# Two float32r parts instead of three bf16 parts in a two-layer attention kernel, with score and maxima matmuls on separate row tiles

**Profiler page.** The page is one execution under the profiler, slowest core; times in us unless marked ns, Lnnn a source line. Parts: engine busy times, 40 slices in busy tenths (PEclk is TensorE's granted clock), DMA queues, the critical chain, the costliest instruction groups (busy, mean ns, idle before and its releaser), DMA issues.

```text
span 671.0 us, 14234 instructions
## 1 busy us (share of the span) xinstructions
PE 569.9 (85%) x5186; PEld 238.5 (36%) x5186; DVE 486.8 (73%) x1652; ACT 399.0 (59%) x913; POOL 247.0 (37%) x424
## 2 busy tenths in 40 slices
PE   4003799799999999999689999999679999999975
PEld 2001333233333443443223443443223444334334
DVE  3672988688888877878558877778558878888213
ACT  3010167467677668667456668668456667676851
POOL 6253484122212245585302245585302233212123
PEclk9555989799999999999979999999979999999995
DMA  8421222010101001120201011130201011100001
GB/s 178 122 96 72 61 61 72 28 47 2 46 10 40 14 34 33 47 80 30 82 13 71 13 62 33 62 91 26 82 18 71 10 64 34 68 8 2 3 1 31
DMA packets 17845, 32.15 MB, mean 48 GB/s; under 512 B 1744, under 2 KB 12656, under 8 KB 16048
## 3 DMA queue, kind: packets, MB, share of 16 engines
q1 hardware_dynamic: 16992, 30.41, 14.1%
q10 hardware_dynamic: 784, 0.84, 0.6%
HBM read 19.32 MB, written 7.34 MB: 40 GB/s over the span
## 4 chain that ended last, share of the span: by engine, by line
PE 69%; DMA 11%; DVE 8%; ACT 7%; SPq 2%; issue 2%; POOL 1%; ACTq 0%; DVEq 0%
PE bank L951 23%; PE bank L998 20%; PE bank L1006 15%; DMA qg<-top_partsT 5%; ACT probs L668 4%; PE bank L878 3%; PE bank L929 2%; DVE masked L848 2%; PE bank L872 2%; DMA rot<-rot 2%; PE bank L914 2%; DMA kg<-scratch_k 2%; DVE top_lo L853 2%; DMA scratch_q<-qk_parts 1%; ACT xn L595 1%
## 5 line engine op out<-in xcount | busy, mean ns | idle before, releaser
L668 ACT ACTIVATE probs<-bank 128x512 f32<-128x512 f32 (+3 forms) x768 | 337.8, 491 | 178.7 <-PE bank L998 176.1
L848 DVE CUSTOM_DVE_ANT_0 masked<-bank,causal 128x256 bf16<-128x256 f32 (+3 forms) x512 | 228.4, 485 | 99.5 <-PE bank L1006 97.8
L1006 PE MATMUL bank<-kg,qg 125*128 125x512 bf16 (+3 forms) x768 | 247.0, 335 | 48.9 <-DMA kg<-scratch_k 44.3
L998 PE MATMUL bank<-qg,kg 128*128 128x512 bf16 (+3 forms) x768 | 244.8, 334 | 27.5 <-DMA qg<-top_partsT 24.1
L951 PE MATMUL bank<-probs,vg 128*32 128x256 f32 (+3 forms) x3072 | 204.8, 339 | 3.4 <-ACT ctxT L638 1.1
L561 POOL TENSOR_SCALAR_AFFINE_SELECT probs<-probs 128x512 f32<-128x512 f32 x128 | 81.3, 635 | 289.6 <-ACT probs L668 289.6
L853 DVE TENSOR_REDUCE top_lo<-bank 128x1 f32<-128x512 f32 x256 | 163.5, 683 | 28.9 <-PE bank L1006 28.8
L998 PEld LDWEIGHTS bank<-qg,kg 128*128 128x128 bf16 x768 | 72.3, 98 | 166.3 <-ACT probs L668 105.9
L1006 PEld LDWEIGHTS bank<-kg,qg 125*128 125x128 bf16 x768 | 76.0, 99 | 90.4 <-issue 48.8
L951 PEld LDWEIGHTS bank<-probs,vg 128*32 128x32 f32 x3072 | 60.7, 108 | 126.6 <-issue 96.8
L848 DVE DVE_READ_ACCUMULATOR2_ANT top<- 128x1 f32 x512 | 41.6, 81 | 0.0
(11 more groups left out here) (65 smaller groups left out, 364.6 us busy)
## 6 DMA issues: line engine op xcount, KB each, us to landing
qg<-scratch_q SPq DMA_DIRECT2D x16, 576.0 KB
kg<-scratch_k SPq DMA_DIRECT2D x24, 192.0 KB
rot<-rot SPq DMA_DIRECT2D x32, 128.0 KB, 2.4
scratch_k<-qk_parts SPq DMA_DIRECT2D x8, 384.0 KB, 2.6
scratch_q<-qk_parts SPq DMA_DIRECT2D x8, 384.0 KB, 2.8
turn<-in_tables SPq DMA_DIRECT2D x4, 512.0 KB
qg<-top_partsT SPq DMA_DIRECT2D x128, 3.0 KB
kg<-scratch_k SPq DMA_DIRECT2D x24, 48.0 KB
```

The lines of the kernel that those rows point to most:

```text
L668: nc.scalar.activation(probs[u % P_RING][:, j, 0:width(t)], bank[score_bank(e)[0]][:, 0:width(t)], ACT.Exp, scale=SCALE).then_inc(exp_done, 1)
L848: nc.vector.tensor_tensor_reduce(masked[:, m % M_RING, 0:w], bank[MAX_BANK + m % M_RING][:, 0:w], causal[:, CHUNK - w:CHUNK], 1.0, LOWEST, ...
L998: nc.tensor.matmul(bank[sbank][:, 0:w], kg[k][:, jk, P * kt:P * (kt + 1)], qg[k][:, j, q0:q0 + w], start=True, stop=True).then_inc(scores, 1)
L1006: nc.tensor.matmul(bank[MAX_BANK + m % M_RING][:, 0:mw], qg[k1][0:MAX_ROW, j, P * T:P * (T + 1)], kg[k1][0:MAX_ROW, jk, key:key + mw], sta ...
```

**Old kernel.**

| | before |
|---|---|
| time, median of 3 runs | 674.29 us (672.6 to 677.66) |
| span of the profiled execution | 671.0 us |
| TensorE busy | 569.9 us (85%), 5186 matmul instructions |
| VectorE busy | 486.8 us (73%) |
| ScalarE busy | 399.0 us (59%) |
| GpSimd busy | 247.0 us (37%) |
| DMA | 32.15 MB, mean 48 GB/s |
| score matmuls (L998) | x768, 244.8 us |
| maxima matmuls (L1006) | x768, 247.0 us |
| value products (L951) | x3072 instructions, 204.8 us |

**Reference program.**

```python
x = x + attn_a(layernorm(x)); x = x + ffn(layernorm(x))
x = x + attn_b(layernorm(x)); x = x + ffn(layernorm(x))
# in both attentions:
scores = jnp.einsum('bhqd,bhkd->bhqk', q, k) / jnp.sqrt(jnp.float32(HD))
scores = jnp.where(causal[None, None], scores, -jnp.inf)
attn = jax.nn.softmax(scores, axis=-1)
ctx = jnp.einsum('bhqk,bhkd->bhqd', attn, v)
# ffn: w = clip(round(w / scale), -8, 7) * scale
y = jnp.einsum('bsd,df->bsf', x, w) + bias
lora = jnp.einsum('bsr,rf->bsf', jnp.einsum('bsd,dr->bsr', x, a), b)
```

**Patch.**

- Queries, keys and maxima are split into two float32r parts instead of three bf16 parts (4 instead of 2 bytes an element): 32 rows of part pairs and 2 maxima rows instead of 72 and 3.
- The operands of the score matmuls lie in partitions 0 to 33 of the tiles, those of the maxima matmuls once more in partitions 64 to 97. Each group is loaded twice, for maxima and for scores, into 2 instead of 3 buffers.
- The value products of a step are issued once, after its last head, at the step's full width.
- The split of the maxima has two instead of four GpSimd operations; their transposes are float32 and 128 columns wide; one DMA instead of four sends their rows.
- In the head, and where the second layer is prepared, one rounding and one subtraction fall out per part that is gone; the buffers of ctxT, xn, turn and probs get smaller.

```diff
-PARTS = 3
+
+
+
+PARTS = 2
 ROWS = PARTS * PARTS * HEAD
 
 
-ALL_ROWS = P
-MAX_ROW = ALL_ROWS - PARTS
+MAX_ROW = ROWS
+S_ROWS = slice(0, ROWS + PARTS)
+M_AT = 64
+M_ROWS = slice(M_AT, M_AT + ROWS + PARTS)
...
 BUFS = 3
+QK_BUFS = 2
 S_RING = 2
 M_RING = 3
-P_RING = 4
+P_RING = 3
...
-        qk_parts = sb("qk_parts", [P, 2, 2, PARTS, CHUNK], BF16)
+        qk_parts = sb("qk_parts", [P, 2, 2, PARTS, CHUNK], F32R)
...
-        qg = [sb(f"qg{k}", [ALL_ROWS, J, SEQ], BF16) for k in range(BUFS)]
-        kg = [sb(f"kg{k}", [ALL_ROWS, J, SEQ], BF16) for k in range(BUFS)]
+        qg = [sb(f"qg{k}", [P, J, SEQ], F32R) for k in range(QK_BUFS)]
+        kg = [sb(f"kg{k}", [P, J, SEQ], F32R) for k in range(QK_BUFS)]
...
-        top_parts = [sb(f"top_parts{c}", [P, CT, J, PARTS], BF16) for c in range(2)]
-        top_partsT = [sb(f"top_partsT{c}", [J * PARTS, CHUNK], BF16) for c in range(2)]
+        top_parts = [sb(f"top_parts{c}", [P, TOPS * (CT - 1) + P], F32R) for c in range(2)]
+        top_partsT = [sb(f"top_partsT{c}", [TOPS, CHUNK], F32R) for c in range(2)]
         probs = [sb(f"probs{k}", [P, J, CHUNK]) for k in range(P_RING)]
-        ctxT = [sb(f"ctxT{c}", [P, CHUNK]) for c in range(2)]
+        ctxT = sb("ctxT", [P, CHUNK])
...
         def rest_of_part0(eng, ns, l, i, s):
-            h = half_of_rot(l, i)
             eng.wait_ge(part0[s], prepared(l, i))
-            ns.tensor_tensor(rot[:, h, s, 1, :], rot[:, h, s, 0, :], part(s, 0, l, i), ALU.subtract).then_inc(left0[s], 1)
-
-        def rest_of_part1(eng, ns, l, i, s):
-            h = half_of_rot(l, i)
-            eng.wait_ge(part1[s], prepared(l, i))
-            ns.tensor_tensor(part(s, 2, l, i), rot[:, h, s, 1, :], part(s, 1, l, i), ALU.subtract).then_inc(part2[s], 1)
+            ns.tensor_tensor(part(s, 1, l, i), rot[:, half_of_rot(l, i), s, 0, :], part(s, 0, l, i).bitcast(F32),
+                             ALU.subtract).then_inc(part1[s], 1)
...
+            def load(G, at, loaded):
+                l, b, g, n = group(G)
+                k = G % QK_BUFS
                 heads = slice(J * g, J * (g + 1))
                 q_rows = scratch[l][0][b, :, :, heads, :].rearrange("a d h n -> (a d) (h n)")
-                sp.dma_start(qg[k][0:ROWS, :, :].rearrange("p h n -> p (h n)"),
-                             q_rows.unsqueeze(0).to_broadcast([PARTS, PARTS * HEAD, J * SEQ])).then_inc(group_in[k], 16)
+                sp.dma_start(qg[k][at:at + ROWS, :, :].rearrange("p h n -> p (h n)").bitcast(F32),
+                             q_rows.unsqueeze(0).to_broadcast([PARTS, PARTS * HEAD, J * SEQ])).then_inc(loaded[k], 16)
 
                 nj = 1 if l == 0 else J
                 for r in range(PARTS):
                     k_rows = scratch[l][1][b, r, :, J * g:J * g + nj, :].rearrange("d h n -> d (h n)")
-                    at = r * PARTS * HEAD
-                    sp.dma_start(kg[k][at:at + PARTS * HEAD, 0:nj, :].rearrange("p h n -> p (h n)"),
-                                 k_rows.unsqueeze(0).to_broadcast([PARTS, HEAD, nj * SEQ])).then_inc(group_in[k], 16)
+                    rows = slice(at + r * PARTS * HEAD, at + (r + 1) * PARTS * HEAD)
+                    sp.dma_start(kg[k][rows, 0:nj, :].rearrange("p h n -> p (h n)").bitcast(F32),
+                                 k_rows.unsqueeze(0).to_broadcast([PARTS, HEAD, nj * SEQ])).then_inc(loaded[k], 16)
+
+            def load_for_maxima(G):
+
+                l, b, g, n = group(G)
+                sp.wait_ge(spilled, 16 * 2 * (CHUNKS * l + PER_BATCH * (b + 1)))
+                if G >= QK_BUFS:
+                    sp.wait_ge(max_scores, PER * (G - QK_BUFS + 1))
+                load(G, M_AT, maxima_in)
+
+            def load_for_scores(G):
+
+
+                if G >= QK_BUFS:
+                    sp.wait_ge(scores, PER * (G - QK_BUFS + 1))
+                load(G, 0, scores_in)
...
             def send_max_rows(G, c):
 
                 sp.wait_ge(partsT_done, halves(G, c))
-                for j in range(J):
-                    sp.dma_start(qg[G % BUFS][MAX_ROW:ALL_ROWS, j, CHUNK * c:CHUNK * (c + 1)],
-                                 top_partsT[c][PARTS * j:PARTS * (j + 1), :]).then_inc(max_rows[c], 16)
+                sp.dma_start(qg[G % QK_BUFS][MAX_ROW:MAX_ROW + PARTS, :, CHUNK * c:CHUNK * (c + 1)].bitcast(F32),
+                             top_partsT[c][:, :].bitcast(F32)).then_inc(max_rows[c], 16)
...
-            load(0)
-            load(1)
+            load_for_maxima(0)
+            load_for_scores(0)
+            load_for_maxima(1)
...
+                    if t == 4 and 0 <= N < GROUPS - 1:
+                        load_for_scores(N + 1)
                     if t == 8 and 0 <= N < GROUPS - 2:
-                        load(N + 2)
+                        load_for_maxima(N + 2)
...
-                steps = 3 * (halves(G, c) - 1)
+                parts = top_parts[c][:, 0:TOPS * CT].rearrange("p (t a j) -> p t a j", t=CT, a=PARTS)
                 if c == 0:
                     pool.wait_ge(max_done, PER * (G + 1))
                 else:
                     pool.wait_ge(top_done, G + 1)
-                nc.gpsimd.tensor_copy(top_parts[c][:, :, :, 0], t).then_inc(top_step, 1)
-                pool.wait_ge(top_step, steps + 1)
-                nc.gpsimd.tensor_tensor(rest[:, c, :, :], t, top_parts[c][:, :, :, 0], ALU.subtract).then_inc(top_step, 1)
-                pool.wait_ge(top_step, steps + 2)
-                nc.gpsimd.tensor_copy(top_parts[c][:, :, :, 1], rest[:, c, :, :]).then_inc(top_step, 1)
-                pool.wait_ge(top_step, steps + 3)
-                nc.gpsimd.tensor_tensor(top_parts[c][:, :, :, 2], rest[:, c, :, :], top_parts[c][:, :, :, 1],
-                                        ALU.subtract).then_inc(parts_done, 1)
+                nc.gpsimd.tensor_copy(parts[:, :, 0, :], t).then_inc(top_step, 1)
+                pool.wait_ge(top_step, halves(G, c))
+                nc.gpsimd.tensor_tensor(parts[:, :, 1, :], t, parts[:, :, 0, :].bitcast(F32), ALU.subtract) \
+                    .then_inc(parts_done, 1)
...
-                flat = bank[T_BANK][0:J * PARTS, 0:CHUNK // 2].bitcast(BF16)
                 for t in range(CT):
-                    ins = nc.tensor.transpose(flat[:, P * t:P * (t + 1)],
-                                              top_parts[c][:, t, :, :].rearrange("p j a -> p (j a)"), ident16[:, :])
+                    ins = nc.tensor.transpose(bank[T_BANK][:, P * t:P * (t + 1)],
+                                              top_parts[c][:, TOPS * t:TOPS * t + P].bitcast(F32), ident[:, :])
...
-            def product(u, half):
+            def product(u):
 
 
                 G, t = divmod(u, NSTEP)
                 c, kt = STEPS[t]
-                w = width(t) // 2
-                q0, p0 = CHUNK - width(t) + half * w, half * w
+                w = width(t)
...
-                    ins = nc.tensor.matmul(bank[O_BANK][VW * j:VW * (j + 1), q0:q0 + w], vg[G % BUFS][:, kt, jk, :],
-                                           probs[u % P_RING][:, j, p0:p0 + w], start=(t == C_STEPS[c][0] and half == 0),
-                                           stop=(t == C_STEPS[c][-1] and half == 1))
-                if half == 1:
-                    ins.then_inc(pv_done, 1)
+                    ins = nc.tensor.matmul(bank[O_BANK][VW * j:VW * (j + 1), CHUNK - w:CHUNK], vg[G % BUFS][:, kt, jk, :],
+                                           probs[u % P_RING][:, j, 0:w], start=(t == C_STEPS[c][0]), stop=(t == C_STEPS[c][-1]))
+                ins.then_inc(pv_done, 1)
...
-                            nc.tensor.matmul(bank[sbank][:, 0:w], kg[k][:, jk, P * kt:P * (kt + 1)],
-                                             qg[k][:, j, q0:q0 + w], start=True, stop=True).then_inc(scores, 1)
+                            nc.tensor.matmul(bank[sbank][:, 0:w], kg[k][S_ROWS, jk, P * kt:P * (kt + 1)],
+                                             qg[k][S_ROWS, j, q0:q0 + w], start=True, stop=True).then_inc(scores, 1)
                         if first:
 
                             T, key, mw, _diagonal = MAX_STEPS[t]
                             m, jk = (u + NSTEP) * J + j, (0 if N + 1 < GPL else j)
                             if m >= M_RING:
                                 pe.wait_ge(max_done, m - M_RING + 1)
-                            nc.tensor.matmul(bank[MAX_BANK + m % M_RING][:, 0:mw], qg[k1][0:MAX_ROW, j, P * T:P * (T + 1)],
-                                             kg[k1][0:MAX_ROW, jk, key:key + mw], start=True, stop=True).then_inc(max_scores, 1)
-                        if j % 2 == 1 and PV_LAG <= u < GROUPS * NSTEP + PV_LAG:
-                            product(u - PV_LAG, j // 2)
+                            nc.tensor.matmul(bank[MAX_BANK + m % M_RING][:, 0:mw], qg[k1][M_ROWS, j, P * T:P * (T + 1)],
+                                             kg[k1][M_ROWS, jk, key:key + mw], start=True, stop=True).then_inc(max_scores, 1)
```

(108 more changed lines are left out.)

36 lines of the change are left out of this document (9 added, 27 removed).

**Estimate beforehand.** TensorE was taken as the bound (busy 31.89 of 32 us), with VectorE taking over after the change. 674 us less 46 for the steps and 2 for the head gave 626 us, range 604 to 664.

**Effect.** Slower: a run takes 36.5% more time than it did.

The changed kernel takes 921.22 us (918.62 to 923.65), the kernel before 675.12 us on the same chip: ratio 1.3653, 95% interval 1.3601 to 1.3705. The forecast was 626 us. The profiled execution spans 922.1 us in place of 671.0.

A forecast was written before the change was run, and what follows sets the result against it.

The forecast's parts named there:

- The step that failed: TensorE's full step: score and maxima share one slot, eight times 0.22 us becomes four; 3.08 us falls to about 2.0.
- stream at the bf16 rate: Score and maxima matmuls: assumed that float32r streams columns as fast as bf16, a condition for the 2.0 us step.
- The products once a step: Value products on TensorE: issued once at twice the width, one of two entries goes, about 0.2 us of each 3.08 us step.
- Row tiles side by side: Score and maxima matmuls: the two row tiles run at the same time and share one slot; no profile row showed it.
- the bound at about 93%: VectorE's maxima stay and take over as bound; 64 us become 58.3, 9% less, over some 518 us: 46 us.
- The head and the stops: First group's 44.3 us wait loses two rounding steps, about 2 us; stalls behind large loads, part of 24.1 us, stay.
- The clock as a remark: TensorE, less busy, may be granted a lower clock at times, eating part of the gain; no size given.
- strongest way to the other side: Half-rate float32r, row tiles not overlapping: step 4.6 us in place of 3.08, time near 900 us; slower in all 0.14.

**Why the prediction was wrong.**

**The step that failed.** The forecast let a full step (512 columns in every matmul) cost TensorE 2.0 us, all of it at 2.4 GHz and with a float32r pair every 0.22 us, and from that took 46 us off. Measured were 4.61 us in the 63 full steps wholly at 1.2 GHz and 3.66 us in the 20 wholly at 2.4 GHz (medians). With the rows filled up alone the kernel took 865 in place of 921 us, with two bf16 parts alone 817 us (one run), with both 664 us, and with the products put back into halves as well 630 us, below the 674 us of before.

**Cause one: the clock, by the rows in use.** The new matmuls use 34 rows of each of two row tiles; those of before used 125 to 128 rows, 53 of them mere padding. TensorE had a mean clock of 0.62 in place of about 0.93, and in one stretch 0.50 although it was busy for 29.56 of 32 us. Taking only the padding out of the kernel before, with nothing else changed, raised the time from 674 us to between 730 and 808 us, by the clock of the run. Filling the rows up in the bf16 form of the row-tiled kernel brought 817 (one run) down to 664 us and the clock from 0.62 to 0.90.

Pauses matter as well as rows. In the kernel before the clock fell to half after TensorE had been busy for only 2.56 of 7 us, and was back after 10.30 us; with the padding taken out it fell after 3.28 of 7 us, and the half clock lasted 75.10 us, though TensorE was busy for 68.37 of them. With 34 rows a row tile it stayed at half while busy for 40.00 of 40 us; with 64 it stayed at full for 133.10 us while busy for 108.04. Few rows don't always mean the low clock: the changed kernel held 2.4 GHz from 356 to 388 us of its span, busy for 26.90 of 32 us. What exactly decides is not shown. The Trainium skill, page "TensorE: Matmul & The Clock Gate", section "What's actually happening", says that the clock is set by how busy the engine has been recently. The falls behind pauses agree; the stretches of 40.00 of 40 us at half and 108.04 of 133.10 us at full contradict it, if busy means the busy share: the measurement decides, and it says that the rows in use count too.

**Cause two: float32r.** The prediction let it stream at the bf16 rate and left its weight loads and its bytes out. A 512-column matmul behind its first does take 0.39 us in both types at 2.4 GHz. But loading its weights takes 0.18 us in place of 0.09, and pairs follow after 0.33 us in place of 0.22. At 1.2 GHz the weight loads take 0.29 in place of 0.10 us and the pairs 0.59 in place of 0.40, so the gap between pairs grows by about what the weight load does at either clock. And each group is loaded twice with four-byte elements: 2048 KB in the second layer in place of 1152. They also run slower: some 53 GB/s, with each transfer writing two copies, in place of 79 with three copies before, so that a group's loads take some 40 us in place of 15 (an estimate from these bytes and rates). The small transfer of maxima rows lands behind them (20.79 us in one case, 106.3 us of waits in all in the float32r kernel with the rows filled up). With the rows filled up, going from float32r to two bf16 parts took 865 to 664 us; between the first scores of groups 8 and 15, in the second layer, it was 364.8 to 256.2 us. How the 201 us divide between the weight loads, the first layer's transfers and the clock lost in each stop was not tried. On the weight loads the Trainium skill, page "TensorE: Matmul & The Clock Gate", section "Weight-path perf modes — Fast Weight Load (FWL) and DoubleRow", says that the fast load is on for 128 weights that are not float32. The traces agree: 0.18 us for float32r, 0.09 us for bf16.

**Why each alone looks small.** In the second layer a float32r group takes about as long at either clock: 49.4 to 57.9 us in the changed kernel, 52.4 to 58.0 us with the rows filled up, but for the last interval of 39.5. So at half clock most of the loads hide behind slow matmuls (44.0 us of waits for maxima rows), and at the higher clock the matmuls wait for the loads (106.3 us), and the clock falls in those waits. Filling the rows gave 57 us in float32r and 154 us in bf16; leaving float32r gave 104 us at 34 rows and 201 us at 64. The 154 and the 104 rest on the one run of 817 us.

**The products once a step: wrong sign.** They were booked as a gain of 0.2 us a step. There are only two score banks, so a third score matmul waits for the first exp. Before, half of the products filled that wait. With only this part of the change in the kernel before, the time rose from 673 to 692 us, and waits for exp from 2.6 to 21.9 us. In the bf16 kernel with 64 rows a tile, putting the halves back took 664 to 630 us. In the changed kernel itself it took only 921 to 915 us.

**Row tiles side by side: right.** Where neither waits for a bank, the score and the maxima matmul of a pair start within 0.01 us of each other. So says the Trainium skill, page "TensorEngine Tiling (Array Packing)", section "Key Properties": tiles run in parallel. With float32r, the short rows and the placement all out of the way, the kernel took 630 us. That is near the 626 us forecast, but not by its mechanism alone: VectorE, which was to be the bound at about 93%, was busy for 27.93 of 32 us and TensorE for 29.09, and the loads had half the bytes. The gain from sharing a slot exists, but not for this change as it stands.

**The head and the stops: small misses.** The forecast took 2 us off the head. The wait for the first keys did shrink, from 44.3 to 40.5 us, but the first score matmul came 9.3 us later, in a stretch at half clock. The waits for the maxima rows were to stay at 24.1 us and rose to 44.0.

**The clock as a remark.** The prediction said that a less busy TensorE might get a lower clock at times, which would eat part of the gain. The term got no number and was tied to idleness alone, and the rows in use were left out. Its strongest way to the other side, near 900 us, named a float32r that streams at half rate and row tiles that don't overlap; neither happened. That this number came close to 921 us is luck: the mechanism was another.

**What to carry to other kernels.**

Before matmuls are cut to fewer rows, ask what the unused rows did: padding that multiplies by zero cost this kernel no time (3.09 us a full step at 2.4 GHz with and without it) and kept the clock up. Before work is moved to the end of a step, look at what it filled between two waits of a small ring of banks. When an operand doubles in bytes, set the bytes of one group, at the rate that the trace shows for transfers of that shape, against the time of one group, and look for small transfers that queue behind the large ones.

**What the runs showed of the hardware that was not expected.**

- The granted clock depended on the rows in use and not on the busy share alone: 0.57 at 100% busy with 72 to 75 rows, 1.00 at 80% busy with 64 and 64 rows. The added rows held only 0 and -1. Behind a stop the half clock lasted 10.30 us with 128 rows and 75.10 us with 75.
- The kernel of before with 75 rows in place of 128 goes either way: its four runs lay between clock 0.74 and 0.84 and between 728.4 and 806.7 us of span, with nothing changed between them. In one run of the row-tiled kernel with two bf16 parts, 34 rows and the products twice a step, stretches of 0.50 and 1.00 held for 40 us and more each.
- Loads of 2048 KB into two tiles of q and k moved at 52 to 59 GB/s, with the 16 DMA engines busy for 0.12 to 0.14 of the time. In the kernel before the share was 0.19 at 79 GB/s, and with two bf16 parts and the rows filled up it was 0.11 to 0.12 in stretches of 5 us at 43 to 52 GB/s: the rate goes with the number of copies that a transfer writes (three, then two) and not with the type. 0.125 and 0.19 are what two and three of 16 engines would give, an estimate; other shapes of the loads were not tried.
